# Convolution of the state-space layer as shifted multiply-adds on VectorE, and the first chunk through the prologue first

## The chip, the cores and the metric

The kernel runs on all 8 cores of one Trainium2 chip. Two cores share a batch of 512 tokens, and each returns 256 of them. The metric is the device time of the slowest core in microseconds (us).

## What is computed

A decoder layer for x of shape (4, 512, 128): a Mamba block, an attention block (self and cross), and a feed-forward block with 8 experts, each behind a layer norm and with a residual. The change lies in the first steps of the Mamba block:

```python
xz = jnp.einsum('bld,de->ble', x, W_in)            # x is normalised; 128 -> 2*256
xin, z = jnp.split(xz, 2, axis=-1)
xc = _causal_depthwise_conv(xin.transpose(0, 2, 1), conv_w, conv_b)   # 4 taps for each of 256 channels
xc = _silu(xc).transpose(0, 2, 1)
x_dbl = jnp.einsum('bld,de->ble', xc, W_xproj)
dt, Bm, Cm = jnp.split(x_dbl, [DT_RANK, DT_RANK + D_STATE], axis=-1)
dt = jax.nn.softplus(jnp.einsum('blr,rd->bld', dt, W_dt) + b_dt)
# then for each step: h = exp(dt*A)*h + dt*B*x ; y = sum(h*C)
```

The causal convolution reaches three tokens back: y[t] = sum over k of w[k] * xin[t - 3 + k] + b.

## The kernel before

Each core works on 512 tokens (the earlier half is zeros on the first core of a pair, or real tokens), in two chunks of CH = 256 tokens. A chunk is CT = 2 tiles of 128 tokens; the 256 channels are DT = 2 tiles of 128. Everything up to the scan is the prologue. Its order on each engine is written out by hand, each engine runs its list in order, and signals (`dconst`, `consts`, `pre_ps`, `silu` and others) name the steps that others wait for.

**Prologue.** SyncE issues all loads from one queue: x of chunk 0 (L379), x of chunk 1 (L380), the taps `cw`, 4 x 256 values sent to all 128 partitions (L381, 512 KB), `w_in` (L382, 256 KB), `cols` (L383, biases and other columns), the projections' weights, then the large ones. VectorE takes the statistics of both chunks (L771, L774), ScalarE their reciprocal deviations (L545, L547), VectorE normalises both chunks (L779), TensorE turns them (L1049), and ScalarE copies them to `xnT` (L559), which has three zero columns ahead (HALO).

**Convolution before.** VectorE multiplies the first half of `w_in` by each of the four taps (L886), so that `w_conv` holds four weight matrices. TensorE then makes the projection and the convolution in one: four matmuls for each chunk and channel tile, each against `xnT` shifted by one token (L1069). z is a plain projection (L1072). ScalarE applies silu with the bias to PSUM (L564).

**From xc to the scan.** `project_x` (L1083, L1086) gives dt's input and B, C; `project_dt` (L1106), `softplus` (L581 to L585) and `steps_dt` (L798 to L810) give dt and u = dt*x; `bc_parts` (L786 to L793) splits B and C into three bf16 parts; `turn_u` (L1049) turns u, and ScalarE copies it to `uT` (L589). GpSimd (L469) and ScalarE (L614) build diagonal matrices from B. `drive` (L1134) multiplies `uT` by these, `decays` (L598) gives exp(dt*A), and VectorE scans (L818). There are 16 scans, one for each chunk and pair of states, each followed by a weighing with C (L835). `keep_busy` (L1054) is filler: matmuls whose result nobody reads.

**GpSimd** fills constants one after the other, each waiting for the one before: `ident`, masks, `v1a` (L447), `v2a`, `v2b`, `k2_stack` (L455, L456), `k_stack` (L457), `ctx4`, `pick_q`. Then it builds the first three diagonals, waits for the convolution, and fills `pick_k` (L520, L522), which lies in the memory of `w_conv`. VectorE makes `pad_col` and `pad_row` (L890, L892). SyncE waits for `pad_row` and `k` (L392, L393) before it issues the pad row and the feed-forward weights w1 and w2 (2 MB each).

Tables of ScalarE's functions are loaded where the function's set changes: natural log and exp at the start, silu ahead of L564, and log and exp again at L642.

## Time and profile before

| | us |
|---|---|
| three runs | 221.03, 221.72, 222.66 (median 221.72) |
| the profiled execution | 222.22 |
| its span on the slowest core (core 0) | 220.5 |
| spans of the eight cores | 216.6 to 220.5 |
| busy on core 0: TensorE, VectorE, ScalarE, GpSimd | 196.7, 134.1, 105.9, 54.8 |

The profiled execution's own time is 1.72 us above its span. Times in the trace count from the first instruction of a core. TensorE's busy time contains the fillers. A line of the timeline gives the start, the duration, the engine, the line of the kernel, the operation, the tiles written and read, and in brackets the idle time before it and what ended it; operations that follow each other are merged with their count. An fp32 matmul shows as two records. The granted clock is 1.00 at 2.4 GHz and 0.50 at 1.2 GHz.

### The profile page before, as it was taken

What the parts mean: (1) busy time and instruction counts of PE and PEld (TensorE: products, weight loads), DVE (VectorE), ACT (ScalarE), POOL (GpSimd) and SP (SyncE); (2) the same over time, 40 slices, a digit from 0 to 9 for tenths busy, and PEclk for the clock granted to TensorE, in tenths of its full rate; (3) what the DMA queues carried; (4) which work ended last, traced back from release to release, by engine and by line L of the source; (5) the groups of instructions that cost most, each with busy time, mean ns of one, the idle gap of its engine ahead of it and who ended that gap; (6) DMA issues with size and microseconds to landing.
All of it is one profiled execution on the core that took longest, in us unless ns stands there. A gap on an engine that the chain in (4) does not pass through costs nothing.

```text
span 220.5 us, 3707 instructions; the slowest of 8 cores (216.6 to 220.5 us)
## 1 busy us (share of the span) xinstructions
PE 196.7 (89%) x1395; PEld 132.8 (60%) x1402; DVE 134.1 (61%) x238; ACT 105.9 (48%) x230; POOL 54.8 (25%) x91
## 2 busy tenths in 40 slices
PE   7299998599989998696899899989899999999994
PEld 2186657367567876333566455654444575899994
DVE  2592598989999799955577986113386244312122
ACT  3313859939736834100488565640352601445350
POOL 6993081167782776420000000000000000000000
PEclk9769999889999999959999999999999999999999
DMA  6846980000000010052300000000000000000000
GB/s 99 226 161 183 309 268 9 1 0 0 0 0 3 21 43 3 3 57 38 33 4 3 1 4 0 4 0 3 0 3 3 1 3 0 3 0 3 0 0 24
DMA packets 5545, 8.37 MB, mean 38 GB/s; under 512 B 2247, under 2 KB 4889, under 8 KB 5145
## 3 DMA queue, kind: packets, MB, share of 16 engines
q1 hardware_dynamic: 5529, 8.15, 15.1%
q8 instruction: 11, 0.18, 0.3%
q14 instruction: 5, 0.04, 0.1%
HBM read 6.88 MB, written 0.13 MB: 32 GB/s over the span
## 4 chain that ended last, share of the span: by engine, by line
PE 64%; DVE 25%; issue 4%; DMA 4%; ACT 1%; SPq 1%; DVEq 0%; ACTq 0%
DVE hs L818 10%; PE ps L1517 7%; PE ps L1510 6%; PE ps L1134 6%; PE ps L1054 5%; PE ps L1069 4%; DVE wy L835 4%; DMA w_in<-in_w_in 4%; PE ps L1164 3%; PE ps L1348 3%; DVE negm L940 3%; PE ps L1279 3%; PE ps L1334 2%; PE ps L1305 2%; PE ps L1357 2%
## 5 line engine op out<-in xcount | busy, mean ns | idle before, releaser
L818 DVE TENSOR_TENSOR_SCAN hs<-dA,ps 128x1024 f32<-128x1024 f32 x16 | 36.4, 2279 | 3.5 <-PE ps L1134 3.5
L1134 PE MATMUL ps<-diag,uT 128*128 128x256 f32 x128 | 36.1, 409 | 1.2 <-issue 1.0
L598 ACT ACTIVATE dA<-dts,a_neg 128x255 f32<-128x255 f32 x64 | 27.0, 496 | 2.6 <-DVE hs L818 2.6
L1134 PEld LDWEIGHTS ps<-diag,uT 128*128 128x128 f32 x128 | 22.9, 199 | 5.3 <-issue 2.6
L487 POOL TENSOR_TENSOR ysum<-ysum,wy 128x512 f32<-128x512 f32 x16 | 20.3, 1272 | 10.5 <-DVE wy L835 9.9
L1054 PE MATMUL ps<-busy 128*128 128x512 bf16 x75 | 21.1, 405 | 1.7 <-DVE dA L765 1.2
L940 DVE TENSOR_REDUCE negm<-ps 128x1 f32<-128x384 f32 (+1 forms) x32 | 18.6, 618 | 4.1 <-PE ps L1306 3.9
L747 ACT ACTIVATE wy<-ps,cols 128x256 f32<-128x256 f32 x32 | 13.1, 469 | 13.0 <-PE ps L1517 11.3
L711 ACT ACTIVATE hs<-ps 128x896 f32<-128x896 f32 x16 | 14.7, 917 | 9.3 <-PE ps L1336 9.2
L835 DVE TENSOR_TENSOR wy<-hs,ps 128x1024 f32<-128x1024 f32 x16 | 19.1, 1197 | 0.0
L1517 PEld LDWEIGHTS ps<-w,wy 128*128 128x128 f32 x128 | 16.3, 192 | 0.8 <-issue 0.2
L1040 DVE SCALAR_TENSOR_TENSOR w_conv<-ps,wte,w_conv 128x128 f32<-128x128 f32 x16 | 4.9, 346 | 19.2 <-PE ps L1517 19.2
L1517 PE MATMUL ps<-w,wy 128*128 128x128 f32 x128 | 16.5, 276 | 0.0
L1510 PE MATMUL ps<-w_conv,w 128*128 128x256 f32 x64 | 16.1, 382 | 0.0
L469 POOL TENSOR_TENSOR diag<-ident,bt 128x256 f32<-128x256 f32 x16 | 10.2, 644 | 20.3 <-DVE wy L835 9.7
L1164 PE MATMUL ps<-wy,ident 128*128 128x512 f32 x22 | 13.0, 685 | 1.7 <-DVE wy L835 1.7
L1054 PEld LDWEIGHTS ps<-busy 128*128 128x128 bf16 x82 | 8.0, 104 | 9.0 <-issue 2.6
L1510 PEld LDWEIGHTS ps<-w_conv,w 128*128 128x128 f32 x64 | 11.2, 191 | 1.1
L1151 PE MATMUL ps<-bcs,select 96*128 96x256 bf16 x32 | 6.2, 276 | 6.0 <-DVE wy L835 6.0
L614 ACT ACTIVATE diag<-ident,bt 128x128 f32<-128x128 f32 x32 | 10.9, 391 | 0.1
L1069 PE MATMUL ps<-xnT,w_conv 128*128 128x256 f32 x32 | 9.1, 451 | 1.9 <-DVE w_conv L886 1.9
L1305 PE MATMUL ps<-k_stack,q_stack 89*128 89x384 bf16 (+1 forms) x32 | 10.3, 357 | 0.4 <-DVE negm L940 0.2
(227 smaller groups left out, 321.8 us busy)
## 6 DMA issues: line engine op xcount, KB each, us to landing
w<-in_w SPq DMA_DIRECT2D x2, 2048.0 KB
mats<-in_mats SPq DMA_DIRECT2D x1, 1028.0 KB, 8.8
k_stack<-parts_k SPq DMA_DIRECT2D x11, 64.0 KB
hs<-in_cw SPq DMA_DIRECT2D x1, 512.0 KB, 6.5
k_stack<-parts_k SPq DMA_DIRECT2D x9, 38.5 KB
x_tok<-in_x SPq DMA_DIRECT2D x2, 128.0 KB, 3.7
w_in<-in_w_in SPq DMA_DIRECT2D x1, 256.0 KB, 7.8
rows<-in_rows SPq DMA_DIRECT2D x1, 196.0 KB, 8.7
```

The costliest lines, as they stand in the source:

```text
L487: pool_summed.by(pool.tensor_tensor(ysum[:, :, :], so_far, new, ALU.add), (c, p, n))
L598: last = nc.scalar.activation(dA[:, order.index((c, p)) % DA_RING, d, n, 1:CH], dts[:, c, d, 1:CH], ACT.Exp, scale=a_neg[:, d, 2 * p + n:2 ...
L818: last = nc.vector.tensor_tensor_scan(hs[:, p, :, :, :].rearrange("p d n t -> p (d n t)"), dA[:, k % DA_RING, :, :, :].rearrange("p d n t ...
L835: weighed.by(nc.vector.tensor_tensor(wy[:, k % W_RING, :, :, :].rearrange("p d n t -> p d (n t)"), hs[:, p, :, :, :].rearrange("p d n t -> ...
L940: s_max.by(nc.vector.tensor_reduce(negm[:, h // GH, i, h % GH:h % GH + 1], ps[:, n % MAX_RING, 0:CH + P * (i + 1)].unsqueeze(1), AX.X, ALU ...
L1054: mm(ps[:, bank, :], busy[:, 0:P], busy[:, :], start=True, stop=True)
L1069: last = mm(ps[:, c, chunk(d)], w_conv[:, k, tile(d)], xnT[:, c * CH + k:c * CH + k + CH], start=(k == 0), stop=(k == CONV - 1))
L1134: last = mm(bank[:, :, tile(t)], uT[:, c, t, tile(d)], diag[:, k % DIAG_RING, 2 * t:2 * t + 2, :].rearrange("p n t -> p (n t)"), start=Tru ...
L1164: last = mm(two(ps[:, 5, :]), ident[:, :], wy[:, order.index((c, p)) % W_RING, :, n, :], start=(p == 0 and n == 0), stop=(p == PAIRS - 1 a ...
L1305: mm(ps[:, n % MAX_RING, 0:w], q_stack[0:KMAX, h, tile(i)], k_stack[0:KMAX, h, 0:w], start=True, stop=False)
L1510: up_ps.by(mm(ps[:, n // 2 % 4, chunk(n % 2)], w1[:, e, tile(f)], fxnT[:, :], start=True, stop=True), (e, f))
L1517: last = mm(ps[:, 4 + e % 2, tile(t)], h1[:, (e * FC + f) % H1_RING, tile(t)], w2[:, e, f, :], start=(f == 0), stop=(f == FC - 1))
```

## The change

The convolution moves behind the projection. TensorE projects each chunk once, with three columns of the chunk before it (259 columns), into PSUM. ScalarE writes the last tap and the bias to `xc` (Identity with a scale for each channel), VectorE adds the other three taps, one multiply-add for each chunk, channel tile and tap, and ScalarE applies silu in place. The taps come as 8 rows of 128 (4 KB), are turned on TensorE and copied by VectorE to `taps`. `w_in` comes in two halves, one for x and one for z. `w_conv` is gone; the tiles that shared its memory get a tile of their own, `late`.

The order changes: chunk 0 goes through statistics, normalisation, transposes and projection ahead of chunk 1; the silu of z comes before that of chunk 1; new fillers stand between. The copy of u for chunk 0 moves from ScalarE to VectorE. `pad_col` and `pad_row` move from VectorE to GpSimd, which fills `pick_k` and these before the first diagonals; three of its bf16 fills are written as 32-bit words, half as many elements.

The diff's core (declarations and renamings left out):

```diff
 # SyncE
             sp.dma_start(x_tok[:, 0:CT, :], xt[:, 0:CT, :]).then_inc(x_in[0], 16)
+            sp.dma_start(w_in[:, 0:DI], w_in_d[:, 0:DI]).then_inc(w_x_in, 16)
+            sp.dma_start(taps_in[:, :], cw_row.rearrange("(a p) -> a p", p=P)).then_inc(taps_from, 16)
+            sp.dma_start(cols[:, :], cols_d).then_inc(cols_in, 16)
             sp.dma_start(x_tok[:, CT:T, :], xt[:, CT:T, :]).then_inc(x_in[1], 16)
-            sp.dma_start(cw[:, :, :].rearrange("p k c -> p (k c)"), cw_row.partition_broadcast(P)).then_inc(w_in_in, 16)
-            sp.dma_start(w_in[:, :], w_in_d).then_inc(w_in_in, 16)
-            sp.dma_start(cols[:, :], cols_d).then_inc(cols_in, 16)
+            sp.dma_start(w_in[:, DI:2 * DI], w_in_d[:, DI:2 * DI]).then_inc(w_z_in, 16)
...
-            sp.wait_ge(dconst.sem, dconst.at("pad_row"))
-            sp.wait_ge(consts.sem, consts.at("k"))
+            sp.wait_ge(consts.sem, consts.at("pad_row"))
 # GpSimd
-            one(pool.memset(k2_stack[:, :, :], 0.0), "k2")
-            one(pool.memset(k2_stack[64:96, :, 0:SK], 1.0), "k2_ones")
-            one(pool.memset(k_stack[64:96, :, 0:CH], 1.0), "k")
+            words = lambda ap: ap.rearrange("p h t -> p (h t)").bitcast(FP32)
+            one(pool.memset(words(k2_stack[:, :, :]), 0.0), "k2")
+            one(pool.memset(k2_stack[64:96, :, :].bitcast(FP32)[:, :, 0:SK // 2], ONES), "k2_ones")
+            one(pool.memset(k_stack[64:96, :, :].bitcast(FP32)[:, :, 0:CH // 2], ONES), "k")
...
-            for s in order[0:DIAG_RING]:
-                diagonal(*s)
-            pool.wait_ge(pre_ps.sem, pre_ps.at(("x", 1, 1)))
             pick_k_sb.by(pool.memset(pick_k[:, :, :], 0.0), "zero")
...
+            pool.wait_ge(cols_in, 16)
+            one(pool.tensor_scalar(pad_col[:, :], col("valid"), -1.0, -NEG, ALU.add, ALU.mult), "pad_col")
+            one(pool.tensor_scalar(pad_row[:, :], ident[0:H, 0:1].to_broadcast([H, CH]), 0.0, pad_col[0:H, 0:1], ALU.mult, ALU.add), "pad_row")
+            for s in order[0:DIAG_RING]:
+                diagonal(*s)
 # ScalarE
+            def take_last_tap(c):
+                act.wait_ge(dconst.sem, dconst.at("taps"))
+                for d in range(DT):
+                    act.wait_ge(pre_ps.sem, pre_ps.at(("x", c, d)))
+                    k = (CONV - 1) * DT + d
+                    last_tap.by(nc.scalar.activation(xc[:, c, d, :], ps[:, DT * c + d, HALO:HALO + CH], ACT.Identity,
+                                                     scale=taps[:, k:k + 1], bias=col("cb")[:, d:d + 1]), (c, d))
             def silu_x(c):
-                act.wait_ge(pre_ps.sem, pre_ps.at(("x", c, DT - 1)))
                 for d in range(DT):
-                    silu.by(nc.scalar.activation(xc[:, c, d, :], ps[:, c, chunk(d)], ACT.Silu, bias=col("cb")[:, d:d + 1]), ("x", c, d))
+                    act.wait_ge(conv.sem, conv.at((c, d, CONV - 2)))
+                    silu.by(nc.scalar.activation(xc[:, c, d, :], xc[:, c, d, :], ACT.Silu), ("x", c, d))
...
             m_rstd_of(0)
+            xnt_copy(0)
             m_rstd_of(1)
-            xnt_copy(0)
-            xnt_copy(1)
             act.wait_ge(cols_in, 16)
             a_exp.by(nc.scalar.activation(a_neg[:, :, :], a_log, ACT.Exp), "a_exp")
+            take_last_tap(0)
+            xnt_copy(1)
+            take_last_tap(1)
             silu_x(0)
+            act.wait_ge(pre_ps.sem, pre_ps.at(("z", 1)))
+            silu.by(nc.scalar.activation(sz[:, :, :], ps[:, 4:6, :], ACT.Silu), "z")
+            xp_copy(0)
             silu_x(1)
-            act.wait_ge(pre_ps.sem, pre_ps.at(("z", 1)))
-            silu.by(nc.scalar.activation(sz[:, :, :], ps[:, 2:4, :], ACT.Silu), "z")
-            xp_copy(0)
             nc.scalar.preload_act_table_set("natural_log_exp_and_others")
             softplus(0)
             xp_copy(1)
             b_copy(0)
             diagonal(*order[0])
-            diagonal(*order[1])
-            ut_copy(0)
             act.wait_ge(dconst.sem, dconst.at("a_neg"))
             decays(*order[0])
+            diagonal(*order[1])
             decays(*order[1])
 # VectorE
+            def convolve(c):
+                for d in range(DT):
+                    dve.wait_ge(last_tap.sem, last_tap.at((c, d)))
+                    for k in range(CONV - 1):
+                        if k:
+                            dve.wait_ge(conv.sem, conv.at((c, d, k - 1)))
+                        conv.by(nc.vector.scalar_tensor_tensor(out=xc[:, c, d, :], in0=ps[:, DT * c + d, k:k + CH], scalar=taps[:, k * DT + d:k * DT + d + 1],
+                                                               in1=xc[:, c, d, :], op0=ALU.mult, op1=ALU.add), (c, d, k))
             for c in chunks:
                 dve.wait_ge(x_in[c], 16)
                 norm_stats(m_stat, lambda s, c=c: (c, s), x_tok, mst, mmv, CT * c)
-            for c in chunks:
                 dve.wait_ge(m_rstd.sem, m_rstd.at((c, "exp")))
                 norm_scale(m_xn, lambda t, c=c: (c, t), x_tok, mmv, mrs, mxn, CT * c)
-            dve.wait_ge(w_in_in, 32)
-            for d in range(DT):
-                dconst.by(nc.vector.tensor_tensor(w_conv[:, :, tile(d)], w_in[:, tile(d)].unsqueeze(1).to_broadcast([P, CONV, P]),
-                                                  cw[:, :, tile(d)], ALU.mult), f"w_conv{d}")
+                if c == 0:
+                    dve.wait_ge(taps_ps.sem, taps_ps.at("taps"))
+                    dconst.by(nc.vector.tensor_copy(taps[:, :], ps[:, 5, 0:CONV * DT]), "taps")
+            convolve(0)
+            convolve(1)
...
             bc_parts(0)
             steps_dt(0)
             bc_parts(1)
+            dve.wait_ge(ut_ps.sem, ut_ps.at(0))
+            ut_sb[0].by(nc.vector.tensor_copy(uT[:, 0, :, :].rearrange("p t d -> p (t d)"), ps[:, 7, :]), "ut")
             scan(*order[0])
 # TensorE
+            def project_in(c):
                 pe.wait_ge(xnt.sem, xnt.at(c))
+                pe.wait_ge(w_x_in, 16)
                 for d in range(DT):
-                    pe.wait_ge(dconst.sem, dconst.at(f"w_conv{d}"))
-                    for k in range(CONV):
-                        last = mm(ps[:, c, chunk(d)], w_conv[:, k, tile(d)], xnT[:, c * CH + k:c * CH + k + CH], start=(k == 0), stop=(k == CONV - 1))
-                    pre_ps.by(last, ("x", c, d))
+                    pre_ps.by(mm(ps[:, DT * c + d, 0:HALO + CH], w_in[:, tile(d)], xnT[:, c * CH:c * CH + HALO + CH], start=True, stop=True), ("x", c, d))
+
+            turn_x(0)
+            pe.wait_ge(taps_from, 16)
+            taps_ps.by(tr(ps[:, 5, 0:CONV * DT], taps_in[:, :], CONV * DT), "taps")
+            keep_busy(2, 4)
+            pe.wait_ge(dconst.sem, dconst.at("halo"))
+            project_in(0)
+            turn_x(1)
+            keep_busy(2, 4)
+            project_in(1)
+            pe.wait_ge(dconst.sem, dconst.at("taps"))
+            pe.wait_ge(w_z_in, 16)
             for d in range(DT):
-                pre_ps.by(mm(ps[:, 2 + d, :], w_in[:, DI + d * P:DI + (d + 1) * P], xnT[:, HALO:], start=True, stop=True), ("z", d))
+                pre_ps.by(mm(ps[:, 4 + d, :], w_in[:, DI + d * P:DI + (d + 1) * P], xnT[:, HALO:], start=True, stop=True), ("z", d))
+            keep_busy(5, 7)
```

`turn_x(c)` is the old loop of transposes for one chunk. `project_x(c)` now waits for the silu of each channel tile ahead of its matmul, and `project_dt(0)` for the silu of z.

## Rows read from the trace of the kernel before

**Rows 1.** The page's first line: span of the slowest core and of all cores.

```profile
span 220.5 us, 3707 instructions; the slowest of 8 cores (216.6 to 220.5 us)
```

**Rows 2.** The chain that ended last, core 0: start us, us, what.

```profile
2.24 7.78 DMA w_in<-in_w_in
10.04 0.70 DVE w_conv L886
10.88 9.05 PE ps L1069 x32
19.93 1.72 PE ps L1072 x4
21.65 1.01 PE ps L1083 x4
...
30.36 0.59 PE ps L1049 x4
...
31.82 1.98 PE ps L1134 x8
33.89 1.91 DVE hs L818
```

**Rows 3.** Stretches, TensorE of core 0: stretch, length, busy (instructions), granted clock, DMA share, GB/s.

```profile
8.00:9.00 1.00, 0.96 (x4) 0.50 1.01 217
...
14.00:15.00 1.00, 1.00 (x4) 0.63 0.26 88
```

**Rows 4.** Timeline of VectorE, core 0: start us, us, what, idle time before it.

```profile
3.40 0.48 DVE L771 BATCH_NORM_STATS2 mst<-x_tok 128x6 f32<-128x128 f32 x2 [1.66 <-DMA x_tok<-in_x]
...
11.49 2.30 DVE L892 TENSOR_SCALAR parts_q<-ident,pad_col 16x256 bf16<-16x256 f32 x1
...
23.73 0.42 DVE L786 CAST bcs<-ps 96x256 bf16<-96x256 f32 x1 [6.06 <-PE ps L1086]
...
25.27 0.42 DVE L793 TENSOR_TENSOR bcs<-bcr,bcm 32x256 bf16<-32x256 f32 x1
...
26.98 0.69 DVE L801 TENSOR_TENSOR dts<-dts,spa 128x512 f32<-128x512 f32 x1 [0.39 <-ACT spa L585]
27.71 0.98 DVE L806 SCALAR_TENSOR_TENSOR u<-dts,cols,xc 128x512 f32<-128x512 f32 x1
```

**Rows 5.** Timeline of GpSimd, core 0.

```profile
5.07 1.80 POOL L447 MEMSET v1a<- 128x2048 f32 x1
...
9.22 2.23 POOL L455 MEMSET k_stack<- 96x2560 bf16 x1
11.51 2.15 POOL L456 MEMSET k_stack<- 32x2464 bf16 x1
...
27.50 2.24 POOL L469 TENSOR_TENSOR diag<-ident,bt 128x256 f32<-128x256 f32 x3 [8.75 <-ACT bt L573]
```

**Rows 6.** Timeline of ScalarE, core 0.

```profile
4.59 0.20 ACT L547 ACTIVATE mrs<-mrs 128x2 f32<-128x2 f32 x1
...
16.51 0.84 ACT L564 ACTIVATE xc<-ps,cols 128x256 f32<-128x256 f32 x2 [4.77 <-PE ps L1069]
...
23.08 1.28 ACT L642 ACT_TABLE_LOAD   x1
24.79 0.84 ACT L581 ACTIVATE spa<-ps,cols 128x256 f32<-128x256 f32 x2 [0.42 <-PE ps L1106]
```

**Rows 7.** Timeline of VectorE, cores 1, 2 and 5, one line of each.

```profile
3.64 0.49 DVE L771 BATCH_NORM_STATS2 mst<-x_tok 128x6 f32<-128x128 f32 x2 [1.90 <-DMA x_tok<-in_x]
...
4.69 0.60 DVE L779 TENSOR_SCALAR hs<-x_tok,mmv,mrs 128x128 f32<-128x128 f32 x2
...
5.07 1.97 DVE L779 TENSOR_SCALAR hs<-x_tok,mmv,mrs 128x128 f32<-128x128 f32 x2
```

**Rows 8.** Timeline of TensorE, core 0: the four transposes of normalised x.

```profile
7.75 1.21 PE L1049 MATMUL ps<-ident,hs 128*128 128x128 f32 x4 [2.62 <-DVE hs L779]
```

**Rows 9.** One line of the kernel, L859: duration ns min/median/max, first and last start.

```profile
L859 DVE SCALAR_TENSOR_TENSOR dts<-ps,cols,parts_q x2: 484/484/485, 106.4 to 157.1; 128x256 f32<-128x256 f32 x2
```

More of the change, by code:

```diff
@@ L105, in decoder_kernel @@
         w_in = sb("w_in", [P, 2 * DI])
-        w_conv = sb("w_conv", [P, CONV, DI])
+        late = sb("late", [P, CONV, DI])
+        taps_in = sb("taps_in", [CONV * DT, P])
+        taps = sb("taps", [P, CONV * DT])
         w_xp = sb("w_xp", [P, DT, RANK + 2 * N])
@@ L204, in decoder_kernel @@
         hT = dts[:, 0, 0, :]
-        after_conv = w_conv[:, :, :].rearrange("p k (t d) -> p k t d", t=CT)
-        pick_k = w_conv[:, :, :].rearrange("p k c -> p (k c)").bitcast(BF16)[:, 0:H * PICK_W].rearrange("p (h m) -> p h m", h=H)
-        x2, fxn, acc = (after_conv[:, k, :, :] for k in range(3))
-        fxnT = w_conv[:, 3, :]
+        late_tiles = late[:, :, :].rearrange("p k (t d) -> p k t d", t=CT)
+        pick_k = late[:, :, :].rearrange("p k c -> p (k c)").bitcast(BF16)[:, 0:H * PICK_W].rearrange("p (h m) -> p h m", h=H)
+        x2, fxn, acc = (late_tiles[:, k, :, :] for k in range(3))
+        fxnT = late[:, 3, :]
         fst = sb("fst", [P, CT, 6])
@@ L259, in decoder_kernel @@
                      ["v1_one", "v2a_one"] + [f"v2b_one{c}" for c in range(GH)] +
-                     ["k2", "k2_ones", "k", "ctx4", "pick0", "pick_q"])
+                     ["k2", "k2_ones", "k", "ctx4", "pick0", "pick_q", "pad_col", "pad_row"])
         pick_k_sb = sig("pick_k_sb", ["zero", "ones"])
-        dconst = sig("dconst", ["busy", "eps", "halo", "cut", "identb", "w_conv0", "w_conv1", "ones_k", "pad_col", "pad_row", "a_neg", "dp0", "dp1"])
+        dconst = sig("dconst", ["busy", "eps", "halo", "cut", "identb", "ones_k", "taps", "a_neg", "dp0", "dp1"])
+        taps_ps = sig("taps_ps", ["taps"])
         a_exp = sig("a_exp", ["a_exp"])
@@ L270, in decoder_kernel @@
         pre_ps = sig("pre_ps", [("x", 0, 0), ("x", 0, 1), ("x", 1, 0), ("x", 1, 1), ("z", 0), ("z", 1)])
-        silu = sig("silu", [("x", 0, 0), ("x", 0, 1), ("x", 1, 0), ("x", 1, 1), "z"])
+        last_tap = sig("last_tap", [(c, d) for c in chunks for d in range(DT)])
+        conv = sig("conv", [(c, d, k) for c in chunks for d in range(DT) for k in range(CONV - 1)])
+        silu = sig("silu", [("x", 0, 0), ("x", 0, 1), "z", ("x", 1, 0), ("x", 1, 1)])
         xp_ps = sig("xp_ps", [(0, "dt"), (0, "bc"), (0, "b"), (1, "dt"), (1, "bc"), (1, "b")])
@@ L278, in decoder_kernel @@
         ut_ps = sig("ut_ps", chunks)
-        ut_sb = sig("ut_sb", chunks)
+        ut_sb = [sig(f"ut_sb{c}", ["ut"]) for c in chunks]
         diags = [sig(f"diags{t}", order) for t in range(CT)]
@@ L1058, in _, with turn_x @@
             pe.wait_ge(dconst.sem, dconst.at("identb"))
-            for c in chunks:
+            def turn_x(c):
                 pe.wait_ge(m_xn.sem, m_xn.at((c, CT - 1)))
```

31 lines of the change are left out of this document (13 added, 18 removed).

## The prediction

> **What bounds the kernel now.** I read the page's head first: core 0 is the slowest at 220.5 us, the fastest core takes 216.6 [rows 1]. The profiled execution took 222.22 us, so 1.72 us lie around the span, and it stands 0.50 above the median of 221.72. Then the chain in order of time [rows 2]. Up to 33.89 us, where the first scan starts, it is a single file: the transfer of `w_in` lands at 10.02, VectorE multiplies taps into weights, 32 matmul records of the convolution run to 19.93, z to 21.65, then the projections, the turning of u, the first drive, the scan. From there VectorE alternates scans and weighings, and 186.6 us follow. The change touches almost nothing behind that scan, so the question is when the first scan starts. Third, the clock [rows 3]: granted 0.50 (1.2 GHz) from about 8 us on, full (2.4 GHz) again from about 14.4, after TensorE had been busy without a break since 10.88. The convolution's first 3.5 us therefore ran at half rate. Last, VectorE and GpSimd side by side [rows 4, 5]: an operation on 16x256 elements at 11.49 took 2.30 us and ended with GpSimd's 2.15 us memset that began at 11.51.
>
> **The first chunk's way in.** The old order joins both chunks: VectorE normalises only after both statistics, and the weights wait for a transfer queued behind 512 KB of broadcast taps. In the new one w_x is second in the queue, where 128 KB of x lay before; that landed in time for statistics at 6 us on core 0. Neither it nor the 4 KB of taps is late for what follows. cols and the second half of x come next, with 298 KB ahead where `w_in` had 768 KB ahead; I take 5 to 7 us.
>
> Chunk 0: statistics start at 3.40 on core 0 [rows 4]; aggregates and the two activations end at 4.79 [rows 6]. The normalisation of two tiles then wants to start at 4.83 and 5.11. But GpSimd's `v1a` memset starts at 5.07 and holds to 6.87 [rows 5]. The rows of other cores show both outcomes [rows 7]: on core 2 both tiles ran at 4.69 in 0.60 us together, on core 5 two tiles that began at 5.07 took 1.97, until the memset was over. Three of the eight cores began their first statistics at 3.40 to 3.64 [rows 4, 7], too late to slip in front, and the time is that of the slowest core. So I take the caught case: chunk 0 normalised at 7.05. With the lock the sum below is 216.6, and a mere slowing would give the 214.8 of the uncaught rival.
>
> Behind it: two transposes 0.4 (four took 1.21 us, mostly at half clock [rows 8]), taps turned and copied 0.2 to 0.3, so VectorE is free for chunk 1 at about 7.85. Its statistics and aggregates take 0.77 (3.40 to 4.17) and the activations 0.62 (4.17 to 4.79): 9.25. There the `k2_stack` memset has begun, at 9.22. Cast to 32-bit words it has half the elements, so 2.23 becomes about 1.15, and 2.15 becomes about 1.1 for the next [rows 5]. Two tiles, two memsets: done between 10.7 (one catches) and 11.6 (both, as at 11.49 in the old trace). I take 11.6.
>
> Two waits are new here. VectorE waits for the turned taps before chunk 1's statistics, which stand behind it; that costs the 0.2 to 0.3 above. ScalarE waits for chunk 1's variance before `a_exp` and the first taps; they lie idle until 9.3, but VectorE is not free for its taps before 11.6 anyway.
>
> **The convolution.** Removed: two weight products and 16 matmuls (9.05 us). Added: four matmuls of 259 columns (0.51 each, as two of 256 take 1.01 in the projection [rows 2]), four taps on ScalarE (0.42 each, as its silu [rows 6]), and twelve multiply-adds on VectorE. One such operation, from PSUM and a 128x256 tile, takes 0.47 to 0.485 [rows 9]; each waits for the one before, about 0.04 more, so 0.525 and 6.3 us in all. Bounds: 0.47 back to back (5.6), and 0.98, the price of the 512-wide one at 27.71 [rows 4] (11.8). I take the first row, which has the same operands. Chunk 1's six come before chunk 0's step sizes, because ScalarE does `silu_x(1)` ahead of `softplus(0)`. So all twelve are on the path: 11.6 + 6.3 = 17.9.
>
> **From there to the scan.** ScalarE: the last silu 0.45 to 0.7 (the copy of the projection sits in front of it), 18.6; table load 1.28, 19.9; softplus began at 24.79 in the old trace and dt, which waits for it, at 26.98 [rows 4, 6], so 2.16 without the gap: 22.05. VectorE: dt 0.69, u 0.98 [rows 4]: 23.8. Then the second chunk's `bc_parts`, 2.0 where nothing disturbs (23.73 to 25.69 [rows 4]): 25.8. In the old trace the second one took 4.15, with GpSimd's memset of `pick_k` and its copy running; these move ahead of the diagonals, into GpSimd's idle time, so only three diagonals (2.24 [rows 5]) meet it. Then the moved copy of u, 0.59 on ScalarE before; on VectorE between 0.42 (96x256 from PSUM [rows 4]) and 0.98, and I take 0.7: 26.5. Drive 0.2 and 1.98, scan at 28.8.
>
> TensorE in parallel: after chunk 1 is normalised at 11.6, transposes 0.4, copy 0.4, projection 1.05, z 1.72, five fillers 1.1: its projection starts at 16.3. In the old trace it was 9.3 us from there (21.65) to the end of turning u (30.95 [rows 2]); so 25.6, hidden behind VectorE's 25.8 by 0.2 only.
>
> **Costed at nothing.** `pad_col` and `pad_row` on GpSimd: that engine had nothing to do from 18.75 to 27.50; without the cover they would cost VectorE the 2.30 that they cost before. They come after the shortened memsets and `pick_k`, so the SyncE queue waits for them until about 18, little longer than for the old memsets, with the pad row, w1, w2 and b2 behind; the feed-forward part needs w1 only near 187 us. a_neg and the two diag_dp products on VectorE run after 17.9, when the memsets are over. The silu table load, 1.28, hides under the first taps. One rule speaks against the new table loads: the Trainium skill (ScalarE: Activation LUTs, What ACT_TABLE_LOAD costs) gives about 1.38 us of drain beside each 1283 ns load, by which the sum would be 218.0. The row shows less, and that is a rival below.
>
> **Sum.** First scan at 28.8 for 33.89: 5.1 us less. 222.22 - 5.1 = 217.1 for an execution like the profiled one, and 216.6 against the median.
>
> **Rivals.**
> - The clock falls in the new prologue. On the caught core TensorE idles from about 5.1 to 7.05 and again from 9.1 to 11.6; in the old trace it fell to half after an idle stretch of 2.6 us (2.62 ahead of 7.75 [rows 8]). For: these lengths. Against: the new fillers. Half rate adds 2 to 3.5 us to transposes, projection, z and fillers, which then bind: scan at 30.4 to 31.9, median 218.2 to 219.7.
> - No core is caught at 5.07. Then chunk 1 is normalised at about 8.2, the taps end at 14.5, the small products meet GpSimd's copies until 17.4, and the scan starts near 27.0: 214.8. If they slip through, 25.1 and 212.9. For: five of eight cores. Against: all eight must.
> - The taps become the bound (the other side). If VectorE pays p per tap, the scan starts at 28.8 + 12(p - 0.525), which passes 33.89 at p = 0.95 and costs over 1% from p = 1.13. For it: 0.98 at 27.71, next to GpSimd's diagonals. At 1.2 the median would be 224.7. Against: that operation was 512 wide with both tensors in SBUF, while a tap reads PSUM and one SBUF tensor; the weight product ran through a memset in its usual time (0.70 at 10.04). By the same section of the Trainium skill's page SBUF — State Buffer a VectorE instruction with one SBUF input outside the two-port modes does not contend.
> - The gain does not reach the end: the scan stage or a later low-clock stretch takes back 3 to 5 us. I see no transfer or engine that gets later; the tails behind the scan differ by core (186.6 here), 220 to 221.5.
> - A table switch costs more than its load. After the load at 23.08 ScalarE was idle until 24.79, 0.43 us, put down to TensorE [rows 6]; a drain hidden there is at most 0.43, so 217.0 and no more.
>
> **How the numbers follow.** The caught core at full clock 0.40: 216.6. Clock falls 0.24: about 219.0. Uncaught 0.18: 214.8. Gain lost 0.09: 220.8. Taps too dear 0.06: 224.7. Drain 0.03: 217.0. A change within 1% (219.5 to 223.9) is about what cannot be told from none. Below 219.5 lie the first, third and last case and most of the second: 0.80. Within 1%: the rest of the second and the fourth, 0.14. Slower: 0.06. The range runs from 213.0, near the uncaught floor, to 220.5, in the lost-gain case.
>
> **What would show it.** The first scan near 28.8 on the slowest core and near 27 on uncaught ones; a tile of normalisation of about 2 us that ends at 6.9; twelve taps at 0.5 us; clock full through the projections; the tail unchanged near 186. Wrong if a tap takes over 0.9, if the scan starts after 32, or if the tail grows.

## The result, and the profile after

| | before | after |
|---|---|---|
| median of the runs, us | 221.62 | 215.83 |
| profiled execution, us | 222.22 | 217.25 |
| its span, slowest core, us | 220.5 (core 0) | 215.5 (core 2) |
| spans of the eight cores, us | 216.6 to 220.5 | 210.8 to 215.5 |
| first scan on that core, us | 33.89 | 27.75 |
| from there to the end of the span, us | 186.6 | 187.8 |

The kernel is faster: ratio 0.9726, 95% interval 0.9694 to 0.9758. The prediction said 216.6 us for the median and 217.1 for an execution like the profiled one. All ratios are of fast executions alone, while the medians given for e2 and e8 below each contain one slow execution.

The page after, its first line and the granted clock in 40 slices (each 5.4 us; 9 is full):

```profile
span 215.5 us, 3705 instructions; the slowest of 8 cores (210.8 to 215.5 us)
...
PEclk9999998899999999679999999999999999999998
```

The only slices well below full clock lie near 85 to 95 us, far behind the first scan. The stretch that ran at 0.50 before [rows 3] is gone. The same in stretches of TensorE, core 2 after (columns as in [rows 3], each engine's busy time first):

```profile
8.00:9.00 1.00, 1.00 (x6) 0.68 (x4) 0.53 (x4) 0.37 (x2) 0.69 (x6) 1.00 0.75 197
9.00:10.00 1.00, 0.15 (x1) 0.00 (x0) 0.77 (x2) 1.00 (x4) 0.91 (x2) 1.00 0.90 230
...
14.00:15.00 1.00, 1.00 (x5) 0.39 (x4) 0.96 (x3) 0.99 (x3) 0.90 (x2) 1.00 0.00 0
...
85.00:90.00 5.00, 3.23 (x12) 1.93 (x13) 4.97 (x4) 0.47 (x1) 3.76 (x3) 0.75 0.27 40
90.00:95.00 5.00, 4.12 (x8) 1.44 (x7) 2.07 (x7) 0.00 (x0) 0.00 (x0) 0.57 0.29 29
```

From 9 to 10 us TensorE was busy for 0.15 us and kept the full clock.

VectorE of core 2 after, which answers to [rows 4, 7]:

```profile
3.29 0.48 DVE L789 BATCH_NORM_STATS2 mst<-x_tok 128x6 f32<-128x128 f32 x2 [1.48 <-DMA x_tok<-in_x]
...
4.80 2.17 DVE L797 TENSOR_SCALAR hs<-x_tok,mmv,mrs 128x128 f32<-128x128 f32 x2 [0.75 <-ACT mrs L556]
...
9.23 1.27 DVE L797 TENSOR_SCALAR hs<-x_tok,mmv,mrs 128x128 f32<-128x128 f32 x2 [0.67 <-ACT mrs L556]
10.43 5.80 DVE L900 SCALAR_TENSOR_TENSOR xc<-ps,taps,xc 128x256 f32<-128x256 f32 x12
...
20.94 0.69 DVE L819 TENSOR_TENSOR dts<-dts,spa 128x512 f32<-128x512 f32 x1 [0.45 <-ACT spa L602]
...
24.72 0.69 DVE L923 COPY uT<-ps 128x512 f32<-128x512 f32 x1
27.75 2.29 DVE L835 TENSOR_TENSOR_SCAN hs<-dA,ps 128x1024 f32<-128x1024 f32 x1 [2.33 <-PE ps L1167]
```

and GpSimd of the same core, which answers to [rows 5]:

```profile
5.08 1.81 POOL L453 MEMSET v1a<- 128x2048 f32 x1
...
9.19 1.17 POOL L462 MEMSET k_stack<- 96x1280 f32 x1
```

The second tile of chunk 0 was caught: the two took 2.17 us where 0.60 is usual, and ended at 6.97, just behind the fill (5.08 + 1.81 = 6.89). On the other seven cores the two tiles started at 4.47 to 4.62 and took 0.60. Core 0 is one of them:

```profile
4.62 0.60 DVE L797 TENSOR_SCALAR hs<-x_tok,mmv,mrs 128x128 f32<-128x128 f32 x2 [0.75 <-ACT mrs L556]
...
8.20 5.80 DVE L900 SCALAR_TENSOR_TENSOR xc<-ps,taps,xc 128x256 f32<-128x256 f32 x12
...
25.85 4.66 DVE L835 TENSOR_TENSOR_SCAN hs<-dA,ps 128x1024 f32<-128x1024 f32 x2 [2.33 <-PE ps L1167]
```

TensorE of core 2 after, from the projection on, which answers to [rows 2]:

```profile
8.06 1.09 PE L1093 MATMUL ps<-xnT,w_in 128*128 128x259 f32 x4
...
11.46 1.14 PE L1093 MATMUL ps<-xnT,w_in 128*128 128x259 f32 x4
12.44 1.88 PE L1107 MATMUL ps<-xnT,w_in 128*128 128x512 f32 x4
14.15 1.24 PE L1077 MATMUL ps<-busy 128*128 128x512 bf16 x5
15.33 1.08 PE L1115 MATMUL ps<-xc,w_xp 128*64 128x256 f32 x4
...
24.03 0.66 PE L1072 MATMUL ps<-ident,u 128*128 128x128 f32 x4
```

This shows where the time came from. The projection of chunk 1 starts at 11.46, later than the whole old convolution did (10.88). But from there to the first x_proj it was 10.77 us before (21.65 - 10.88) and is 3.87 now (15.33 - 11.46). So x_proj comes 6.3 us earlier and the first scan 6.1; the tail gives back 1.1.

ScalarE of core 2 after, which answers to [rows 6]:

```profile
12.26 1.02 ACT L575 ACTIVATE xc<-ps,cols,taps 128x256 f32<-128x256 f32 x2 [0.85 <-PE ps L1093]
13.30 1.28 ACT L581 ACT_TABLE_LOAD   x1
14.60 0.72 ACT L581 ACTIVATE xc<-xc 128x256 f32<-128x256 f32 x2
...
16.44 0.37 ACT L585 COPY xdbl<-ps 64x256 f32<-64x256 f32 x1 [0.21 <-PE ps L1115]
16.71 0.72 ACT L581 ACTIVATE xc<-xc 128x256 f32<-128x256 f32 x2
17.45 1.28 ACT L661 ACT_TABLE_LOAD   x1
18.74 0.84 ACT L598 ACTIVATE spa<-ps,cols 128x256 f32<-128x256 f32 x2
```

Two readings that matter below. The table load for silu stands behind the last-tap activations of chunk 1 and ahead of silu of chunk 0, in nobody's shadow: chunk 0's six taps were done at about 13.3 and silu began at 14.60. And silu of chunk 1 began at 16.71, 0.5 us after its last tap (16.2): ScalarE was still at x_proj's copy.

### The profile page after: what moved, and what is told of

It reads as the page before. It is cut to its first block, busy times and chain, and to the rows that moved or that the text cites. A ratio compares the mean times of both kernels' runs of the same rounds, so it can differ in the third digit from the quotient of the medians.

```text
span 215.5 us, 3705 instructions; the slowest of 8 cores (210.8 to 215.5 us)
## 1 busy us (share of the span) xinstructions
PE 192.4 (89%) x1388; PEld 127.6 (59%) x1388; DVE 133.4 (62%) x248; ACT 106.7 (50%) x233; POOL 51.7 (24%) x93
## 4 chain that ended last, share of the span: by engine, by line
PE 58%; DVE 26%; ACT 8%; issue 5%; DMA 1%; DVEq 0%; ACTq 0%
DVE hs L835 9%; PE ps L1550 7%; PE ps L1543 7%; PE ps L1167 5%; PE ps L1077 5%; DVE wy L852 4%; PE ps L1197 3%; PE ps L1381 3%; DVE negm L963 3%; PE ps L1312 3%; PE ps L1367 2%; PE ps L1338 2%; ACT dA L615 2%; PE ps L1390 2%; DVE hs L797 2%
## 5 line engine op out<-in xcount | busy, mean ns | idle before, releaser
L1077 PE MATMUL ps<-busy 128*128 128x512 bf16 x91 | 25.7, 407 | 1.2 <-DVE dA L783 1.2
L1063 DVE SCALAR_TENSOR_TENSOR late<-ps,wte,late 128x128 f32<-128x128 f32 x16 | 4.9, 346 | 19.2 <-PE ps L1550 19.2
L1550 PEld LDWEIGHTS ps<-w,wy 128*128 128x128 f32 x128 | 16.3, 192 | 0.8 <-issue 0.2
L1543 PE MATMUL ps<-late,w 128*128 128x256 f32 x64 | 16.1, 382 | 0.0
L1077 PEld LDWEIGHTS ps<-busy 128*128 128x128 bf16 x91 | 8.9, 104 | 10.0 <-issue 3.2
L1543 PEld LDWEIGHTS ps<-late,w 128*128 128x128 f32 x64 | 11.2, 191 | 1.1
L981 DVE COPY spa<-ps 128x256 f32<-128x256 f32 x8 | 3.4, 425 | 11.7 <-PE ps L1499 6.0
```

Of the source, the lines that this page charges most:

```text
L1077: mm(ps[:, bank, :], busy[:, 0:P], busy[:, :], start=True, stop=True)
L1543: up_ps.by(mm(ps[:, n // 2 % 4, chunk(n % 2)], w1[:, e, tile(f)], fxnT[:, :], start=True, stop=True), (e, f))
L1550: last = mm(ps[:, 4 + e % 2, tile(t)], h1[:, (e * FC + f) % H1_RING, tile(t)], w2[:, e, f, :], start=(f == 0), stop=(f == FC - 1))
```

## Experiments

Theory: the first scan came earlier because chunk 0 has a short path, kept at full clock, and what remained on the slowest core is the tile caught behind the v1a fill. Rivals: the taps on VectorE set the scan; the gain is only the half clock of the old convolution; only the short queue counts. Ratios are to the kernel before, with their 95% intervals; after stands at 0.9726.

| run | first scans by core, us | median, us | ratio |
|---|---|---|---|
| e1_no_catch | 25.8 to 26.7 | 214.66 | 0.9668 [0.9637, 0.9698] |
| e2_x_second | 27.8 to 29.8 | 218.25 | 0.9804 [0.9769, 0.984] |
| e3_taps_twice | 26.7 to 28.5 | 215.76 | 0.9721 [0.9678, 0.9764] |
| e4_before_filled | 30.7 to 32.0 | 219.59 | 0.988 [0.9844, 0.9916] |
| e5_hold_no_filler | 26.2 to 27.8 | 216.44 | 0.9728 [0.9678, 0.9777] |
| e6_hold_taps_twice | 29.1 to 31.5 | 218.14 | 0.9805 [0.9776, 0.9835] |
| e7_early_table | 25.9 to 26.8 | 215.71 | 0.9701 [0.9673, 0.9729] |
| e8_early_table_late_fill | 25.6 to 26.1 | 215.39 | 0.9682 [0.9649, 0.9716] |
| e9_both_first | 28.8 to 30.4 | 219.09 | 0.9864 [0.9845, 0.9883] |
| e10_wide_taps | 26.7 to 31.4 | 218.81 | 0.9846 [0.9817, 0.9875] |
| e11_taps_in_turn | 24.4 to 24.6 | 213.98 | 0.9631 [0.9615, 0.9647] |
| e12_both_first_held | 29.2 to 30.0 | 218.67 | 0.9827 [0.9786, 0.9867] |

**The catch, taken away (e1) and aimed at every core (e2).** Edits of the kernel after:

```diff
 e1_no_catch
+            pool.wait_ge(m_xn.sem, m_xn.at((0, CT - 1)))
             one(pool.memset(v1a[:, :, :, :], 0.0), "v1")
 e2_x_second
-            sp.dma_start(x_tok[:, 0:CT, :], xt[:, 0:CT, :]).then_inc(x_in[0], 16)
             sp.dma_start(w_in[:, 0:DI], w_in_d[:, 0:DI]).then_inc(w_x_in, 16)
+            sp.dma_start(x_tok[:, 0:CT, :], xt[:, 0:CT, :]).then_inc(x_in[0], 16)
```

> The changed kernel, with GpSimd holding its v1a memset until chunk 0 is normalised. Theory (the slowest core is one whose normalisation met that memset): in the changed kernel core 2 was caught (2.17 us for two tiles, first scan at 27.75) and the seven others were not (0.60 us, scans at 25.7 to 26.5). With the wait no core is caught, all first scans lie at 25.7 to 26.8, the slowest span falls from 215.5 to about 213, and the median to 214.2 to 214.9, about 1 us under the changed kernel's 215.83. Rival (the slowest core is slow for the low clock in its tail, not for the memset): the median stays at 215.8. Second rival (GpSimd's later memsets then meet chunk 1's normalisation or the small products): first scans near 27, no gain.

> The changed kernel with the first two loads exchanged: w_x ahead of chunk 0's x. Theory of the catch: x lands about 0.5 us later on all cores, the first statistics start at 3.6 or later, so every core's normalisation waits for the v1a memset until about 6.9; all eight first scans lie near 27.7 to 28.2, and the slowest of eight caught cores gives 216.5 to 217.5. If the catch does not decide, only the 0.5 us of later landing appears: 216.0 to 216.4, with normalisations of 0.6 us.

In e1 no core is caught, the slowest first scan comes at 26.7, and the ratio falls by 0.006 (1.3 us; the two intervals just overlap). What spread is left has a catch of its own: on cores 3, 4 and 6 (scans at 26.5 to 26.7) the two `diag_dp` products met GpSimd's cast into `pick_q` and its `pick_k` fill and took 2.51 us, on the other five (25.8 to 26.1) 0.50 to 1.07.

In e2 the normalisation of chunk 0 lasts 2.0 to 2.2 us on six cores instead of 0.60; on cores 2 and 3 it is x itself that came late (first statistics at 4.83 and 4.62). VectorE of core 0 of e2:

```profile
4.97 2.06 DVE L797 TENSOR_SCALAR hs<-x_tok,mmv,mrs 128x128 f32<-128x128 f32 x2 [0.74 <-ACT mrs L556]
```

Seven late scans more cost 0.008 over after (1.7 us). Six cores also lost the clock, those on which TensorE had idled for 1.79 to 2.23 us ahead of its first transposes; the two that idled for 1.52 and 1.54 kept it. On cores 0, 1, 3 and 4 it was back by 12 us and the scan came at 27.9 to 28.0; on cores 5 and 7 it stayed at 0.50 from 10 to 15 us, and the scan came at 29.7 to 29.8. So the catch is worth 1.3 to 2.0 us on its core (27.75 against 25.7 to 26.5 in the profile after), and more where the clock goes with it.

**The price of the taps (e3, e6).** e3 issues chunk 1's six taps of the kernel after twice; e6, with e1's wait, all twelve. The copy goes to a scratch tile:

```diff
+                        nc.vector.scalar_tensor_tensor(out=yz[:, d, :], in0=ps[:, DT * c + d, k:k + CH], scalar=taps[:, k * DT + d:k * DT + d + 1],
+                                                       in1=xc[:, c, d, :], op0=ALU.mult, op1=ALU.add)
```

> The changed kernel with three more multiply-adds for each channel tile of chunk 1, into a tile that nobody reads yet: 6 x 0.483 = 2.9 us more on VectorE. As predicted (all twelve taps on the path): nearly all of it arrives at the first scan, and the time is 218.5 to 218.8. Rival (read from the changed kernel's chain on core 2, which runs over TensorE's projection, z and the fillers to ScalarE, with the taps done at 16.14 and the silu of chunk 1 starting at 16.71): about 0.6 us of slack first, so 2.3 us at the scan and 217.9 to 218.3. If the taps were off the path: 215.8.

> The kernel after with the v1a fill held back, and each of the twelve tap instructions issued twice, the copy into a scratch tile: 12 x 0.483 = 5.8 us more work on VectorE ahead of silu, with nothing left out of the result. Six extra taps moved the first scan of an undisturbed core by only about 1.1 us. Theory of slack: on an undisturbed core silu of chunk 1 starts 0.6 to 0.9 us after its taps are done, as ScalarE is still at the z gate and the copy for x_proj, and dt's product starts 0.45 us after softplus, as VectorE is still at the B and C parts; so the first 1.1 to 1.4 us are free and the rest is on the path: first scan near 30.2, time 218.7 to 219.6 us against 214.66 with single taps. Rival, all of it on the path as the prediction had it: 220.2 to 220.8 us. Rival, the taps are hidden: under 216 us.

e3's time is that of the last case, taps off the path, although its first scan on core 0 came at 26.94, 1.1 us later than after's 25.85. No core was caught in its profiled execution, one was in that of after, so its time can't be told apart from that. e6 has no catch to confuse it. VectorE of its core 4, the copy in L901, the tap itself in L903:

```profile
7.83 0.48 DVE L901 SCALAR_TENSOR_TENSOR yz<-ps,taps,xc 128x256 f32<-128x256 f32 x1
8.23 0.47 DVE L903 SCALAR_TENSOR_TENSOR xc<-ps,taps,xc 128x256 f32<-128x256 f32 x1
8.74 0.48 DVE L901 SCALAR_TENSOR_TENSOR yz<-ps,taps,xc 128x256 f32<-128x256 f32 x1
...
17.87 0.48 DVE L903 SCALAR_TENSOR_TENSOR xc<-ps,taps,xc 128x256 f32<-128x256 f32 x1
```

The 24 instructions take 10.5 us, not 11.6: one that reads nothing of its predecessor's output follows after 0.40 us, one that does after 0.51. So 4.7 us were added, not 5.8. The table load for softplus moved by 3.55 (core 4 of e6 18.81, core 0 of e1 15.26), the scan by about 3.3 (the middle of the eight cores), the ratio by 0.0137 (3.0 us); that the time lies under the forecast 218.7 fits the 1.1 us that were not added. Over 1 us of the taps was slack, as forecast, and the rest is on the path. The slowest core of e6, core 5, lost more: its drive began after 1.57 us of idle time and took 3.60 instead of 1.97, at a granted clock of 0.50 from 28 to 31 us. The taps are close behind ScalarE, not clear of it.

**The old kernel's clock (e4).** The kernel before, with more filler:

```diff
-            keep_busy(10, 4)
+            keep_busy(20, 4)
...
                 xnt_ps.by(last, c)
+            keep_busy(8, 4)
```

> The kernel before, with ten more fillers ahead of the transposes and eight behind them, so that TensorE's clock should not fall in the prologue. Theory: of the 9.05 us of the old convolution about 2.1 were the half clock; on core 0 the 32 records take 6.9 us, the first scan comes near 31.8, and the time is 219.3 to 219.8. Rival (the old prologue was bound by the transfer of w_in and the clock did not matter): 221.6. If the clock falls anyway, 221.6 too, with a granted clock of 0.50 in the rows from 11 to 14 us.

TensorE of its core 0 (9.05 us in [rows 2]):

```profile
9.69 7.08 PE L1070 MATMUL ps<-xnT,w_conv 128*128 128x256 f32 x32
```

At full clock the old convolution takes 2 us less and the kernel 219.59 us: 2.7 of the 6 us could have been had without the change.

**The new filler (e5).** e1 without its three new `keep_busy` calls (2, 2 and 5 matmuls).

> The kernel after with the v1a fill held back as in the run without a catch (214.66 us), and without the three new keep_busy calls (2, 2 and 5 filler matmuls). If TensorE keeps the full clock through the short projection without them, the time stays at 214.2 to 215.2 us and the projections still take about 1.1 us for four records. If the filler is what keeps the clock, the granted clock falls to about half in some stretch between 8 and 14 us, the projection and z go from 1.1 and 1.9 us towards 2 and 3.5, the first scan moves from 25.8 to 27 or later, and the time is 215.7 to 217.5 us.

Core 4 lost the clock: 0.82 from 8 to 9 us, 0.50 from 9 to 15, after TensorE had been idle for 1.05 us. TensorE of that core:

```profile
8.66 0.69 PE L1073 MATMUL ps<-ident,hs 128*128 128x128 f32 x2 [1.05 <-DVE hs L798]
9.81 2.10 PE L1094 MATMUL ps<-xnT,w_in 128*128 128x259 f32 x4 [0.46 <-ACT xnT L569]
11.70 3.62 PE L1106 MATMUL ps<-xnT,w_in 128*128 128x512 f32 x4
```

1.14 and 1.88 us become 2.10 and 3.62, and its scan comes at 27.75. Core 2 lost part of it (1.80 and 2.96; scan 26.5), the six others scan at 26.2 to 26.3. One core is enough, since the slowest sets the time: 216.44 against 214.66. The intervals of the two ratios overlap, so the cost in time is likely rather than shown.

**The order of the first chunk (e9, e12).** e1 with the statistics of both chunks ahead of either normalisation, and TensorE's transposes and ScalarE's copies in that order too. The core of the edit:

```diff
             turn_x(0)
+            turn_x(1)
             pe.wait_ge(taps_from, 16)
...
             project_in(0)
-            turn_x(1)
-            keep_busy(2, 4)
```

> The kernel after with the v1a fill held back, and the order of the first chunk undone: VectorE takes the statistics of both chunks before it normalises either, TensorE transposes both chunks before the first projection, ScalarE in the same order. Everything else of the change stays (convolution on VectorE, taps as 8 rows, queue order). The x tiles of chunk 1 land near 6 us, so chunk 0 is normalised near 7.7 us instead of 5.1, its taps begin near 9.3 instead of 8.1, and the last tap ends near 15.1 instead of 13.9. With the 2.4 us of slack that the doubled taps showed behind the taps on ScalarE and VectorE, little of it should reach the scan: theory, first scan +0.3 to +0.8 us against the run without a catch, 214.9 to 215.6 us. Rival: the order is what the gain comes from, and the scan goes back by the whole 1.2 to 2.6 us that chunk 0 is late: 216 to 217.5 us.

I had missed what the wait of e1 does here: released by chunk 0's tiles, the fill caught chunk 1's. VectorE and GpSimd of core 0 of e9:

```profile
6.43 2.68 DVE L798 TENSOR_SCALAR hs<-x_tok,mmv,mrs 128x128 f32<-128x128 f32 x4
```

```profile
7.16 1.81 POOL L454 MEMSET v1a<- 128x2048 f32 x1 [2.15 <-DVE hs L798]
```

So e12 holds the fill back until chunk 1's tiles are done (`m_xn.at((1, CT - 1))`).

> As the run with both chunks first, whose 219.09 us mix two things: the v1a fill, released by chunk 0's normalised tiles, started at 7.16 us and caught the two normalisations of chunk 1 (four took 2.68 us in place of about 1.1). Here the fill waits for chunk 1's tiles instead, so that it meets neither; only the order of the first chunk is undone. Theory that the catch was most of it: the four normalisations take 1.1 to 1.2 us and end near 7.6, projection of chunk 0 starts near 9.2 instead of 10.8, the clock is kept, the first scan comes at 27.0 to 27.6 us, 215.7 to 216.6 us; the order is then worth 1.0 to 2.0 us. Rival, the order itself and the waits and half clock that come with it: the scan stays at 28.3 us or later, 217.5 to 219 us, and the order is worth 3 us or more.

VectorE of core 0 of e12:

```profile
7.02 1.17 DVE L798 TENSOR_SCALAR hs<-x_tok,mmv,mrs 128x128 f32<-128x128 f32 x4
...
11.63 5.82 DVE L901 SCALAR_TENSOR_TENSOR xc<-ps,taps,xc 128x256 f32<-128x256 f32 x12 [2.32 <-ACT xc L576]
...
18.01 1.84 DVE L919 TENSOR_SCALAR diag_dp<-ident,cols 128x128 f32<-128x128 f32 x2
...
22.88 0.76 DVE L820 TENSOR_TENSOR dts<-dts,spa 128x512 f32<-128x512 f32 x1
```

and TensorE and GpSimd of the same core:

```profile
7.77 1.13 PE L1073 MATMUL ps<-ident,hs 128*128 128x128 f32 x4 [2.43 <-DVE hs L798]
...
9.86 2.84 PE L1094 MATMUL ps<-xnT,w_in 128*128 128x259 f32 x8
```

```profile
18.11 1.59 POOL L525 MEMSET late<- 128x1792 bf16 x1
```

The catch of the normalisation is gone and nearly the whole loss stays: 218.67. TensorE waits 2.43 us for the second chunk, its transposes take 1.13 for four (two took 0.41 on core 2 after) and its projection starts at 9.86 instead of 6.31 on core 0 after; the taps start 3.4 us later. Against e1 the ratio is 0.016 higher (3.5 us).

But not all of this is the order. e12's own wait moved GpSimd's whole list back by 3 us (the fill starts at 8.31 on core 0, at 5.27 in e1), so that its later cast and the `pick_k` fill (here in the tile `late`) meet `a_neg` and `diag_dp`: the two products take 1.83 to 1.84 us on all eight cores, against 0.50 on core 0 of e1. VectorE is then late with B, C and dt, and dt's product starts at 22.88, 1.5 us after softplus was done at 21.37. Without that the scan of core 0 would come near 28.1 (an estimate: 29.58 - 1.5). e9 points the same way: for its catch its taps start 0.95 later than e12's (12.58), and 29.08 - 0.95 is 28.1 too. Against 25.9 on core 0 of e1 the order is thus worth about 2.2 us. This still contains half rate: the granted clock was 0.50 from 9 to 10 us on five cores, and on the other three, where it reads 1.00, the projection's eight records took 3.65 to 3.66 us (in after 1.09 and 1.14 for four each). No run parts the order from that.

**The queue (e10).** e1 with the 512 KB transfer of the taps put back ahead of `w_in`; nothing reads it. In the kernel before it also stood behind x of chunk 1; here it stands ahead of it, so this queue is not the old one:

```diff
+            sp.dma_start(before_scan[:, T * D:T * D + CONV * DI], cw_row.partition_broadcast(P)).then_inc(w_z_in, 16)
             sp.dma_start(w_in[:, 0:DI], w_in_d[:, 0:DI]).then_inc(w_x_in, 16)
...
-            pe.wait_ge(w_z_in, 16)
+            pe.wait_ge(w_z_in, 32)
```

> The kernel after with the v1a fill held back, and the 512 KB broadcast of the taps put back on the queue where it stood before, behind x and ahead of the projection's weights; its copy is not used, the taps still come as 8 rows. What is put back is the transfer alone. The weights, the taps and chunk 1 of x then land some 2.5 to 3.5 us later (the projection's weights landed at 10.02 us in the kernel before). Theory that the short queue carries a good part of the gain: projection of chunk 0 at 8.8 to 9.6 us instead of 6.3, last tap near 16 instead of 13.9, first scan +1 to +2 us, 215.8 to 216.8 us. Rival, there is room in the DMA engines and only the work moved to VectorE counts: 214.4 to 215.0 us. Rival, everything in front of the taps moves by the full transfer: over 217 us.

My theory was too small; the time is that of the last rival, but not for its reason. The transfer on core 2 (KB, us to landing), and VectorE of core 0:

```profile
hs<-in_cw SPq DMA_DIRECT2D x1, 512.0 KB, 5.8
```

```profile
8.72 0.49 DVE L791 BATCH_NORM_STATS2 mst<-x_tok 128x6 f32<-128x128 f32 x2 [1.92 <-DMA x_tok<-in_x]
```

What came late is x of chunk 1: its statistics start at 7.4 to 9.0 us by core (in e1 5.8 to 6.5, in the kernel before 3.9 to 6.0), so TensorE waits ahead of its second projection. The first projection, behind the taps and `w_in`, starts at 6.3 to 9.1 (in e1 6.1 to 6.9). Where the projections took their usual 1.1 us (cores 0, 1, 3 and 5) the scan comes at 26.7 to 28.0; where one or both took 1.4 to 1.9 (cores 2, 4, 6 and 7) at 28.9 to 31.4, and these set the time. On cores 4, 6 and 7 the granted clock was 0.50 there. The ratio goes back by 0.018 (4.0 us). On the four undisturbed cores the scan follows 16.3 to 16.7 us after the second projection starts, as in e1 (16.7 on core 0). So the 4.0 us are mostly the price of a late second chunk, which neither kernel has, and of the clock that went with it. What the old queue cost, by its late `w_in`, no run shows.

**Toward a better version (e7, e8, e11).** All have e1's wait. e7 loads silu's table early; e8 also moves the `pick_k` fill and copy behind the first scan's diagonal; e11 adds the two last edits:

```diff
 e7
             xnt_copy(1)
+            nc.scalar.preload_act_table_set("silu_and_others")
             take_last_tap(1)
 e11
-            keep_busy(5, 7)
...
-                for d in range(DT):
-                    dve.wait_ge(last_tap.sem, last_tap.at((c, d)))
-                    for k in range(CONV - 1):
-                        if k:
+                for k in range(CONV - 1):
+                    for d in range(DT):
+                        if k == 0:
+                            dve.wait_ge(last_tap.sem, last_tap.at((c, d)))
+                        else:
```

> The kernel after with the v1a fill held back, and the table for silu loaded by hand right behind the copy of chunk 1's transposes, ahead of the last-tap activations of chunk 1, so that it no longer stands between the taps and silu of chunk 0. Its 1.28 us then lie in a stretch where ScalarE waits 0.85 us for the projection; the taps on VectorE wait at most for the last-tap activation of chunk 1, which has 0.4 us of slack. Silu of chunk 0 starts about 0.9 us earlier, silu of chunk 1 is bound by its last tap (13.9 us instead of 14.5), the table load for softplus starts 0.55 us earlier, and VectorE's B and C parts come 0.45 us later than they are then wanted: if VectorE takes over as the bound, 0.1 us is gained (214.5 us), if the parts come earlier with x_proj, 0.4 to 0.6 us (214.1 to 214.3 us).

> As the run with the early silu table, and GpSimd's pick_k fill and copy (1.59 and 0.83 us) moved from ahead of the first diagonals to behind the first scan, so that VectorE's diag_dp and B and C parts (0.61 and 0.87 us against 0.37 and 0.29 for the same instructions later) no longer meet them. If those encounters and the table set the time of the first scan on an undisturbed core, it comes at 24.8 to 25.2 us instead of 25.8, and the time is 213.4 to 214.0 us. If TensorE's order (dt projection of chunk 1 ahead of the transposes of u) takes over at once, the scan comes at 25.4 to 25.7 and the time is 214.2 to 214.6 us. If the fill delays a later diagonal, the scan comes early and the time is still 214.6 us or more.

> As the run with the early silu table and the later pick_k fill, and two changes: the taps of the two channel tiles are issued in turn (tap k of tile 0, tap k of tile 1), so that no tap waits for the one issued just before it, and the five filler matmuls ahead of the first x_proj are left out, as they ended 1.0 us after silu was done there. With doubled taps an instruction that did not depend on the one before it followed after 0.40 us, one that did after 0.51 us. Theory: twelve taps take 4.8 to 5.0 us instead of 5.8, the last ends near 13.1 us, x_proj of chunk 0 starts near 12.3 instead of 13.2, the table load for softplus near 14.5 instead of 15.3, and the first scan comes at 24.6 to 25.1 us instead of 25.6 to 25.8. The time goes by the slowest core, and its tail behind the first scan has been 186 to 188 us, by whether its clock falls near 90 us; with 0.7 us less ahead of it the median is 213.8 to 214.8 us. Rival: without the filler the clock falls again between z and x_proj, the scan comes at 25.8 or later, 215 us or more.

e7 gained nothing: silu of chunk 0 was done at 12.2, but x_proj stood behind five filler matmuls. ScalarE and TensorE of core 1 of e7:

```profile
11.53 0.71 ACT L582 ACTIVATE xc<-xc 128x256 f32<-128x256 f32 x2
...
14.34 0.37 ACT L586 COPY xdbl<-ps 64x256 f32<-64x256 f32 x1 [1.06 <-PE ps L1117]
```

```profile
12.05 1.24 PE L1079 MATMUL ps<-busy 128*128 128x512 bf16 x5
13.22 1.08 PE L1117 MATMUL ps<-xc,w_xp 128*64 128x256 f32 x4
```

e8's scans come about 0.3 us earlier than e1's, at a time no different from e1's. In e11 x_proj follows z (12.16 on core 3, 13.20 on core 2 of e8). VectorE of its core 3:

```profile
8.33 2.42 DVE L904 SCALAR_TENSOR_TENSOR xc<-ps,taps,xc 128x256 f32<-128x256 f32 x6
11.23 2.51 DVE L904 SCALAR_TENSOR_TENSOR xc<-ps,taps,xc 128x256 f32<-128x256 f32 x6 [0.47 <-ACT xc L577]
...
24.61 4.64 DVE L838 TENSOR_TENSOR_SCAN hs<-dA,ps 128x1024 f32<-128x1024 f32 x2 [2.36 <-PE ps L1170]
```

Six taps in turn take 2.4 to 2.5 us instead of 2.9, all scans lie at 24.4 to 24.6, and 213.98 us (0.9631 [0.9615, 0.9647]) beats after clearly. Against e1 the scan is over 1.2 us earlier and the time 0.0037 (0.8 us) lower, which the intervals don't separate. e11 leaves out the filler and turns the taps at once; what each gave is not divided.

## Why the prediction held, and where its steps missed

The median came 0.8 us under the forecast and the profiled execution 0.15 above it. That is luck in part. Two misses cancel: the scan came 1.05 earlier than forecast and the tail 1.15 longer. And only the profiled execution, the slowest of the four, is known to have had a caught core, as the forecast assumed; in the other three the slowest cores took 212.8 to 214.1 us, hardly more than in e1 (212.3 to 213.8), and no trace shows them.

- **The caught tile: right for the profiled execution.** One core in the profile instead of an unnamed one of three; 2.17 us and an end at 6.97 against 7.05. The Trainium skill (SBUF — State Buffer, Who interferes with whom) describes this as an exclusion for the whole instruction; core 2 of after (an end 0.08 behind the fill's) and core 0 of e9 agree.
- **Chunk 1 normalised at 11.6: too late by 1.1.** One of the two tiles met the 1.17 us fill, not both: 10.50.
- **Twelve taps at 0.525, 6.3 in all: too dear.** They took 5.80, 0.483 each: the added 0.04 for the wait was not there to pay, as the spacing of dependent taps averages what one lasts. 16.2 instead of 17.9.
- **"So all twelve are on the path": wrong on the caught core.** The chain runs over TensorE's projection and z, x_proj and ScalarE's silu, table load and softplus; the taps end 0.5 us before ScalarE asks for them. e6 shows how near they are: a further 4.7 us cost 3.0. On core 0 of e12 the chain does run over them; they end at 17.4 there.
- **"The silu table load hides under the first taps": wrong.** It sat behind chunk 1's last-tap activations, and silu of chunk 0 waited for it until 14.60. Taking it away alone (e7) brought nothing, as the filler in front of x_proj was as long. The forecast had that filler in TensorE's path, but not as the twin of the load.
- **From the last silu on: right.** From the start of softplus to dt 2.20 (2.16 forecast), the copy of u 0.69 (0.7), and from its end to the scan 2.34 (25.41 to 27.75; 26.5 to 28.8 forecast).
- **TensorE hidden by 0.2: a tie.** x_proj started at 15.33, not 16.3, and u was turned at 24.69, 9.36 later (9.3 forecast); VectorE's parts ended at 24.61, so TensorE ended 0.08 behind.
- **The drain beside a table load: not seen.** By the Trainium skill (ScalarE: Activation LUTs, What ACT_TABLE_LOAD costs) about 1.38 us would stand beside each load. Here the load ended at 18.73 and softplus began at 18.74; the measurement decides.
- **The rivals.** No core caught: forecast 214.8 with the scan near 27.0; e1 gave 214.66, but with the scan at 25.8 to 26.7, and beside a kernel before that took 222.34 in that session (at the same ratio, 221.62 would give 214.3). Its "small products meet GpSimd's copies" was seen on three cores of e1. The clock: it held on all cores in the profile after, and e5 speaks for the filler as what keeps it on the slowest core. The taps as bound: no, 0.483 against the 0.95 from which it decides. The gain lost later: in small. Core 2's tail is 187.8 where core 0's is 185.0 (210.8 - 25.85), and core 2's clock was 0.75 and 0.57 from 85 to 95 us, core 0's 1.00. "The tail unchanged near 186" was thus off by 1.1. Such a stretch came on two to seven cores in every profile, in e11's too (0.50 from 85 to 90 on cores 3 and 6, tails 187.4 and 187.5). What decides which core has it was not tried.
- **Where the gain came from.** The forecast put it down to a chain of operations, and TensorE's rows agree: from the start of the convolution (before) or of chunk 1's projection (after) to x_proj 10.77 us became 3.87, of which about 2 were the old half clock (9.05 against 7.08 in e4, 2.7 us of time). The order of the first chunk is worth about 2.2 us by the estimate above. What the queue is worth stays open, since e10 is not the old queue. What the moved work is worth alone stays open too: no run keeps the old convolution under the new order. The parts overlap and don't add up.

## What to carry to other kernels

Find which chunk's first operand could start the chain, and let it pass every engine alone; here that order was worth about 2 us by estimate. A run that undoes one step moves others: e9 and e12 held a fill back and each ran it into something new, and e10 made a second load late. So read in the trace of such a run what else came later before you book its time to the step. After that the slowest of eight cores decides, so look for what only one of them does: a tile that starts 0.2 us too late and meets a fill, or one stretch of lost clock. Before taking a wait off the path, look for a second one of the same length beside it: without the table load alone (e7) nothing was gained, as the filler stood beside it.
